# Narrow attentions: DMA issues spread over three queues, setups shortened, x loaded and stored in overlap

### What is the reference?

```python
# layer 0 attention (l0a): 16 heads x 8 channels, causal, slopes * distance added
q, k, v = (einsum('bld,ed->ble', x, W) + b for each of q, k, v), split into 16 heads
scores = einsum('bhqd,bhkd->bhqk', q, k) / sqrt(8) - slopes * |i - j|, causal
x = x + (softmax(scores) @ v) @ Wo + bo
# layer 2 attention (l2a): 16 heads x 16 channels (real and imaginary parts of 8), causal
scores = (q_r @ k_r + q_i @ k_i) / sqrt(8)
x = x + (softmax(scores) @ [v_r, v_i]) @ Wo
# order of the whole: l0a, norm, reglu, norm, wide attention, norm, quantised mlp, norm,
#                     l2a, norm, gated mlp, norm, chunked attention, norm, ternary mlp, norm
```

### What was edited?

In both narrow attentions, GpSimd issues the loads of the sums (slot 2) and of O (slot 3), ScalarE's queue issues the store of the reciprocals (slot 1, behind its second exponential), and VectorE computes the reciprocals one slot earlier (slot 0). SyncE keeps `store_qk`, `load_qk` and `load_inv`. In the setups the three zeroings of qz are done by GpSimd, VectorE and ScalarE, one each; the presets of vb move from the main block into the setup; the masks are built once for the whole program at the width in which they are used, instead of being copied in each narrow attention; ScalarE spreads the slopes. The load of x is issued by ScalarE at the start of the constants' block, and is waited for at the end of l0a's setup. The final norm stores its eight chunks as they are finished, instead of one store of all of x in a block behind it.

```diff
@@ unit_norm (out is given for the last one alone)
-                nc.vector.tensor_tensor(chunk(dst, n), chunk(src, n), chunk(rstd, n), ALU.mult)
+                nc.vector.tensor_tensor(chunk(dst, n), chunk(src, n), chunk(rstd, n), ALU.mult).then_inc(normalised, 1)
+        if out is not None:
+            @block.sync
+            def _(sp):
+                for n in range(CHUNKS):
+                    sp.wait_ge(normalised, n + 1)
+                    sp.dma_start(chunk(out, n), chunk(dst, n)).then_inc(stored, 16)
+                sp.wait_ge(stored, 16 * CHUNKS)
@@ narrow_attention, setup
                 @block.gpsimd
                 def _(pool):
-                    for b in range(QZ):
-                        nc.gpsimd.memset(qz[b][:, :, :].bitcast(FP32), 0.0).then_inc(zeros, 1)
+                    nc.gpsimd.memset(qz[0][:, :, :].bitcast(FP32), 0.0).then_inc(zeros, 1)
+                    for b in range(VB):
+                        nc.gpsimd.memset(vb[b][:, :, :, :], 0.0).then_inc(v_zeros, 1)
+                    pool.wait_ge(v_zeros, VB)
+                    for b in range(VB):
+                        nc.gpsimd.memset(vb[b][:, :, :, D:D + 1], 1.0)
+                @block.scalar
+                def _(act):
+                    nc.scalar.activation(qz[2][:, :, :].rearrange("p h x -> p (h x)"), c.ident[:, 0:1].to_broadcast([P, 16 * SEQ]),
+                                         ACT.Copy, scale=0.0).then_inc(zeros, 1)
+                    if a.biased:
+                        act.wait_ge(slope_ready, 2)
+                        nc.scalar.activation(slope_rows[:, :, :], slope[:, :].bitcast(FP32).unsqueeze(2).to_broadcast([2, 16, SEQ]),
+                                             ACT.Copy).then_inc(slope_ready, 1)
                 @block.vector
                 def _(dve):
-                    for half in range(2):
-                        nc.vector.tensor_copy(mask_q[:, 2 * half:2 * half + 2, :], c.mask_q[:, :, :])
-                        nc.vector.tensor_copy(mask_k[:, 2 * half:2 * half + 2, :], c.mask_k[:, :, :])
+                    nc.vector.memset(qz[1][:, :, :].bitcast(FP32), 0.0).then_inc(zeros, 1)
@@ narrow_attention, main block, ScalarE
+            def store_inv(i):
+                hold(act, inv_ready, i + 1)
+                hold(act, inv_loaded, 64 * (i - 1))
+                hold(act, inv_stored, 16 * i)
+                nc.scalar.dma_start(d_inv[i % 2], inv[i % 2][:, :]).then_inc(inv_stored, 16)
...
+                if s == 1 and live_batch(i - 3):
+                    store_inv(i - 3)
@@ VectorE
-                if s == 1 and live_batch(i - 3):
+                if s == 0 and live_batch(i - 3):
                     invert(i - 3)
@@ GpSimd
-            for b in range(VB):
-                nc.gpsimd.memset(vb[b][:, :, :, :], 0.0).then_inc(zeros, 1)
-            pool.wait_ge(zeros, VB)
-            for b in range(VB):
-                nc.gpsimd.memset(vb[b][:, :, :, D:D + 1], 1.0).then_inc(presets, 1)
+            def load_sums(i):
+                hold(pool, o_ready, 2 * (i + 1))
+                hold(pool, inv_ready, i - 1)
+                hold(pool, sums_loaded, 16 * i)
+                rows = o_raw[i % 2][:, :, :].rearrange("p g t -> p (g t)")
+                nc.gpsimd.dma_start(sums[i % 2][:, :], rows[D:P:32, :]).then_inc(sums_loaded, 16)
+            def load_o(i, heads):
+                hold(pool, o_ready, 2 * (i + 1))
+                hold(pool, on_ready, i - 1)
+                hold(pool, oc_loaded, 64 * i)
+                rows = o_raw[i % 2][:, :, :].rearrange("p g t -> p (g t)")
+                for h in heads:
+                    first = h % HG * 4 * D
+                    nc.gpsimd.dma_start(o_c[i % 2][first:first + 4 * D, h // HG, :], rows[32 * h:32 * h + D, :])\
+                        .then_inc(oc_loaded, 16)
...
+                if s == 2 and live_batch(i - 2):
+                    load_sums(i - 2)
+                if s == 3 and live_batch(i - 2):
+                    load_o(i - 2, (0, 1, 2, 3))
@@ SyncE
-            def load_o(i):
-                hold(sp, o_ready, 2 * (i + 1))
-                hold(sp, inv_ready, i - 1)
-                hold(sp, sums_loaded, 16 * i)
-                rows = o_raw[i % 2][:, :, :].rearrange("p g t -> p (g t)")
-                sp.dma_start(sums[i % 2][:, :], rows[D:P:32, :]).then_inc(sums_loaded, 16)
-                hold(sp, on_ready, i - 1)
-                hold(sp, oc_loaded, 64 * i)
-                for h in range(4):
-                    first = h % HG * 4 * D
-                    sp.dma_start(o_c[i % 2][first:first + 4 * D, h // HG, :], rows[32 * h:32 * h + D, :]).then_inc(oc_loaded, 16)
-            def store_inv(i):
...
                 if s == 0 and live_batch(i + 1):
                     store_qk(i + 1)
-                if s == 1 and live_batch(i - 3):
-                    store_inv(i - 3)
                 if s == 1 and live_batch(i + 1):
                     load_qk(i + 1)
                 if s == 3 and live_batch(i - 3):
                     load_inv(i - 3)
-                if s == 3 and live_batch(i - 2):
-                    load_o(i - 2)
@@ Constants
+                @block.scalar
+                def _(act):
+                    nc.scalar.dma_start(x[:, :], dram["x"]).then_inc(self.x_loaded, 16)
@@ program
-            def _(sp):
-                sp.dma_start(x[:, :], d["x"]).then_inc(x_loaded, 16)
-                sp.wait_ge(x_loaded, 16)
...
-            def _(sp):
-                sp.dma_start(out, x[:, :]).then_inc(stored, 16)
-                sp.wait_ge(stored, 16)
```

More of the change, by code:

```diff
@@ L173, in _, with unit_norm @@
                 nc.vector.tensor_tensor(chunk(dst, n), chunk(dst, n), chunk(rstd, n), ALU.mult)
-def unit_norm(nc, layer, c, src, dst, eps=0):
+def unit_norm(nc, layer, c, src, dst, eps=0, out=None):
     SLOTS, CHUNKS = 8, 8
@@ L184, in unit_norm @@
         rstd = k.sb("rstd", [P, TOKENS])
-        act_sq, dve_sq, var_done, ln_ready, rstd_ready = (
-            k.sem(n) for n in ("act_sq", "dve_sq", "var_done", "ln_ready", "rstd_ready"))
+        act_sq, dve_sq, var_done, ln_ready, rstd_ready, normalised, stored = (
+            k.sem(n) for n in ("act_sq", "dve_sq", "var_done", "ln_ready", "rstd_ready", "normalised", "stored"))
         block = stack.enter_context(k.block())
@@ L376, in score @@
                     nc.tensor.matmul(banks[hh].rearrange("p (b t) -> p b t", t=HALF)[:, 0:4:2, :], c.ident_b[:, :],
-                                     c.mask_q[:, :, :], start=True, stop=True, skip_group_check=True)
+                                     c.mask_q[:, 0:2, :], start=True, stop=True, skip_group_check=True)
                 for qb in range(2):
@@ L1610, in narrow_attention @@
     QZ, VB, PT = 3, 4, 3
-    PRESETS = 2 + VB
+    PRESETS = 2
     with ExitStack() as stack:
@@ L1618, in narrow_attention @@
         wo = k.sb("wo", [P, NC, P])
-        mask_q, mask_k = k.sb("mask_q", [P, 4, P], BF16), k.sb("mask_k", [P, 4, P], BF16)
         if a.biased:
@@ L1624, in narrow_attention @@
         kz = [k.sb(f"kz{b}", [P, NT, SEQ], F32R) for b in range(QZ)]
+        vb = [k.sb(f"vb{b}", [P, 2, 16, 32]) for b in range(VB)]
         with ExitStack() as staging:
@@ L1630, in narrow_attention @@
             wo_mean = ks.sb("wo_mean", [P, NC])
-            loaded, wo_loaded, high_ready, zeros, rows_loaded, centred = (
-                ks.sem(n) for n in ("loaded", "wo_loaded", "high_ready", "zeros", "rows_loaded", "centred"))
+            loaded, wo_loaded, high_ready, zeros, v_zeros, rows_loaded, centred = (
+                ks.sem(n) for n in ("loaded", "wo_loaded", "high_ready", "zeros", "v_zeros", "rows_loaded", "centred"))
             sources = [(sq_[:, :, :], w["wq"].rearrange("p (h r) -> p h r", h=16)),
@@ L1661, in _ @@
                     if a.biased:
+                        for b in range(QZ):
+                            for r in range(2):
+                                sp.dma_start(kz[b][BODY + r:BODY + r + 1, :, :].bitcast(FP32),
+                                             c.aug_x[2:3, :].bitcast(FP32).unsqueeze(1).to_broadcast([1, NT, SEQ])).then_inc(rows_loaded, 16)
                         sp.wait_ge(slope_ready, 3)
@@ L1665, in _ @@
                             sp.dma_start(qz[b][BODY:MAXED, :, :].bitcast(FP32), slope_rows[:, :, :].bitcast(FP32)).then_inc(rows_loaded, 16)
[L1666 to L1669, removed]
+                        n += 3 * QZ
+                        sp.wait_ge(c.x_loaded, 16)
                     sp.wait_ge(rows_loaded, 16 * n)
@@ L1674, in _ @@
                 def _(pool):
-                    for b in range(QZ):
-                        nc.gpsimd.memset(qz[b][:, :, :].bitcast(FP32), 0.0).then_inc(zeros, 1)
+                    nc.gpsimd.memset(qz[0][:, :, :].bitcast(FP32), 0.0).then_inc(zeros, 1)
[12 more added lines that the diff above has]
+                                             ACT.Copy).then_inc(slope_ready, 1)
                 @block.vector
                 def _(dve):
```

(78 more changed lines are left out.)

### What did one profiled run look like?

How to read it: one execution, slowest core, us unless ns; L and a number is a source line. 1 busy time by engine, 2 the same in 40 slices (tenths; PEclk the granted TensorE clock), 3 DMA queues, 4 the chain that set the end, 5 groups by cost and what they waited for, 6 DMA issues and landing times. The chain is left out here.

```text
span 4453.2 us, 83714 instructions
## 1 busy us (share of the span) xinstructions
PE 3964.0 (89%) x29915; PEld 3032.4 (68%) x30073; DVE 2548.0 (57%) x4319; ACT 2399.8 (54%) x5297; POOL 1242.9 (28%) x1311
## 2 busy tenths in 40 slices
PE   4999966999999999967799995999979999999967
PEld 3666633677777777734677773788857888888844
DVE  4666645455555555544465654554444676777755
ACT  1555543666666666654355554445444555555534
POOL 2222200343333433400233331000004554445500
PEclk9999988999999999989899997999988999999989
DMA  3444400000000000000577772000000000000000
GB/s 113 119 118 123 113 12 29 1 1 2 2 1 1 2 2 1 1 10 12 151 186 178 186 183 68 1 1 1 1 21 1 1 2 1 2 1 1 1 6 38
DMA packets 200327, 188.84 MB, mean 42 GB/s; under 512 B 37529, under 2 KB 196840, under 8 KB 199162
## 3 DMA queue, kind: packets, MB, share of 16 engines
q1 hardware_dynamic: 196864, 182.53, 15.8%
q10 hardware_dynamic: 3072, 1.05, 0.1%
HBM read 104.71 MB, written 63.96 MB: 38 GB/s over the span
## 5 line engine op out<-in xcount | busy, mean ns | idle before, releaser
L437 ACT ACTIVATE l1a_probs<-l1a_scores,l1a_top 128x128 f32<-128x128 f32 (+1 forms) x1024 | 423.5, 428 | 6.3 <-DVE l1a_top L480 6.3
L1923 ACT ACTIVATE l2a_pt<-l2a_s_t 128x512 f32<-128x512 f32 x384 | 229.7, 602 | 266.0 <-PE l2a_s_t L1796 266.0
L1923 ACT ACTIVATE l0a_pt<-l0a_s_t 128x512 f32<-128x512 f32 x384 | 229.7, 600 | 221.7 <-PE l0a_s_t L1796 220.2
L533 POOL TENSOR_TENSOR l1a_probs<-l1a_probs,l1a_inv 128x256 f32<-128x256 f32 x256 | 156.8, 613 | 684.9 <-DVE l1a_inv L486 684.9
L429 ACT ACTIVATE l1a_qk<-l1a_b_p 128x512 f32<-128x512 f32 x256 | 152.9, 597 | 306.2 <-PE l1a_b_p L348 306.2
L1566 POOL TENSOR_TENSOR l3a_raw<-l3a_raw,l3a_rms 128x1024 f32<-128x1024 f32 x64 | 184.7, 2905 | 391.1 <-DVE l3a_rms L1449 391.1
L535 POOL TENSOR_TENSOR l1a_probs<-l1a_probs,l1a_inv 128x512 f32<-128x512 f32 x256 | 266.2, 1040 | 0.0
L2080 POOL TENSOR_SCALAR_AFFINE_SELECT l2a_pt<-l2a_pt 128x512 f32<-128x512 f32 x256 | 162.4, 635 | 369.1 <-ACT l2a_pt L1923 369.0
L1561 POOL TENSOR_TENSOR l3a_sq<-l3a_raw 128x1024 f32<-128x1024 f32 x128 | 239.5, 1890 | 6.4 <-ACT l3a_raw L1374 6.4
L381 PE MATMUL l1a_scores<-l1a_qk 64*128 64x128 f32 (+1 forms) x2048 | 237.8, 351 | 0.0
L396 PE MATMUL l1a_b_o<-l1a_probs_t,l1a_vb 128*64 128x256 f32 (+1 forms) x2048 | 223.0, 338 | 4.3 <-DVE l1a_ot L499 3.8
(11 more groups left out here) (366 smaller groups left out, 10574.3 us busy)
## 6 DMA issues: line engine op xcount, KB each, us to landing
l2a_dqk<-l2a_qk SPq DMA_DIRECT2D x64, 512.0 KB, 4.2
l2a_qz<-l2a_dqk SPq DMA_DIRECT2D x192, 128.0 KB, 3.5
l2a_kz<-l2a_dqk SPq DMA_DIRECT2D x96, 256.0 KB, 4.4
l0a_qz<-l0a_dq SPq DMA_DIRECT2D x128, 96.0 KB
l0a_kz<-l0a_dk SPq DMA_DIRECT2D x32, 384.0 KB
l0a_dq<-l0a_qk SPq DMA_DIRECT2D x32, 256.0 KB, 2.4
l0a_dk<-l0a_qk SPq DMA_DIRECT2D x32, 256.0 KB, 2.7
l2a_o_c<-l2a_o_raw SPq DMA_DIRECT2D x128, 64.0 KB, 2.5
```

The lines of the kernel that those rows point to most:

```text
L437: last = nc.scalar.activation(probs[n % KEPT][:, hh, cols], scores[n % 2][:, hh * BANK + cols.start:hh * BANK + cols.stop], ACT.Exp, bias= ...
L533: nc.gpsimd.tensor_tensor(kept[:, :, 0:HALF], kept[:, :, 0:HALF], scale[:, 0, :].unsqueeze(2).to_broadcast([P, 2, HALF]), ALU.mult)
L1923: nc.scalar.activation(pt[m % PT][:, u, :, :], s_t[n % 2][:, :].rearrange("p (h t) -> p h t", h=4), ACT.Exp, scale=a.scale).then_inc(exp_r ...
```

### What were the times without the change?

| what | value |
|---|---|
| time, median of 3 runs (lowest, highest) | 4449.52 us (4449.11, 4461.7) |
| the profiled execution, its own time | 4454.92 us |
| its span in the profile | 4453.2 us |
| busy: PE, DVE, ACT, POOL | 89%, 57%, 54%, 28% |
| busy from 60 to 620 us (l0a): PE, DVE, ACT, POOL | 513.57, 326.70, 298.98, 143.83 us |
| the same from 2190 to 2780 us (l2a) | 505.19, 334.96, 301.04, 174.15 us |
| granted TensorE clock in these two stretches | 0.96 and 0.94 of full |
| busy share of the DMA engines in them | 0.40 and 0.68 |
| first load of l0a's setup after the load of x | issued at 19.55 us |

### What was predicted before the run?

TensorE sets the pace in the main loops, so only its waits count there; elsewhere each microsecond removed counts. Gains of 20 + 9 + 7 + 18 - 3 = 51 us from 4449.5 us gave 4398 us, range 4376 to 4426.

### Faster or slower?

The kernel now needs 3.0% more time.

The changed kernel takes 4582.86 us (median of 4 runs, 4577.34 to 4594.81) against 4451.44 us of the kernel before (4 runs): a ratio of 1.0298, 95% interval 1.0274 to 1.0322. It is 3% slower, where 1.2% faster was forecast. The profiled execution has a span of 4575.6 us against 4453.2 us.

The account below looks back on a forecast made before the run.

Parts of the forecast that it names:

- The start gains 20 us: Program start: first work on x moves from 46.15 us to near 26 us, as x's load overlaps constants and setup.
- l2a's setup gains 9 us: l2a's setup, from 2103.6 to 2122.2 us before, gets 9 us shorter, with three zeroings in a row becoming one.
- the end 7 us: End of the program: storing x in eight overlapped pieces instead of one store takes some 7 us off.
- l2a's waits for k (31.6 us) go: l2a's loop: without SyncE's 63 us wait and the issue of sums and O in front, q and k come early enough.
- Part of this becomes a wait for the row of maxima: l2a's loop: part of the 31.6 us saved becomes a wait for the maxima's load, left alone; 18 us gained.
- l0a's loop costs 3 us more: l0a's loop does not wait for k, so no gain; 3 us lost for five DMA issues per batch on GpSimd.
- The strongest way to a slower time: GpSimd's four issues in a row hold masks up 2 us in each of 64 batches: 4541 us; slower had chance 0.03.

### Why was the prediction wrong?

The forecast was 4398 us (4376 to 4426), the time 4583 us. The main cause: the redistribution of the DMA issues put GpSimd's four loads of O and the early 1 MB store of q and k in flight together, just ahead of the 16 KB load of the row of maxima that TensorE needs in every batch. That load went from 2.7 to 5.9 us in l2a (median; its first packet started 3.9 us after the issue instead of 1.4), TensorE's wait for it from 5 to 105 us, and the granted clock of l2a's loop from 0.97 to 0.87, which took 56 us more. Against the changed kernel, with nothing else different: GpSimd's loads of O issued two slots later, 4387 us; the store held until the maxima have landed, 4447 us; all issues back on SyncE, 4418 us. Either one without the other leaves the kernel at or below the time of before (4447 us); together they cost 196 us against the same kernel with the loads of O moved away.

Point by point:

- *The start gains 20 us.* It gained 11.9. The step "the 13 us for x overlap the constants and the setup" was over-sized: the constants' small loads now share the DMA engines with x, and the first use of them moved from 4.8 to 14.4 us. The rest of the setup got shorter as said (26.6 us from its first load to the first work on x before, 17.7 after).
- *l2a's setup gains 9 us, the end 7 us.* 7.7 and 7.5 us. With only these and the start changed, the kernel took 28 us less than the kernel before (4418.4 against 4446.5). Right in mechanism and nearly in size.
- *l2a's waits for k (31.6 us) go, because SyncE no longer stands before the store of the reciprocals and the issues of the sums and O.* The waits went: none is left but the first. Of the two reasons only the second holds. In the kernel before, with nothing changed but the store of q and k moved ahead of the issues of the sums and O, the waits for k fell to 5.1 us while SyncE still stood 37.6 us before the store of the reciprocals; with the store held back and SyncE freed of both, they were 48.7 us.
- *Part of this becomes a wait for the row of maxima, which the change leaves alone; 18 us gained.* This is the step that failed: the load of the maxima, put down as left alone, became TensorE's longest wait in l2a (from 5.2 to 104.7 us). The code of `load_tops` is untouched, but not what moves beside it. SyncE's slow issue of O had kept the store 2.9 us behind the load of the maxima, an order that no semaphore asks for. I counted queues as issue time only, and not the DMA engines under them, though their share was already 0.75 in l2a's loop. Instead of -18 us it was +124.
- *l0a's loop costs 3 us more, for the issues on GpSimd.* Wrong cause and size: +23.4 us, and TensorE's wait for the same load grew by as much, from 20 to 45 us (its median from 2.8 to 3.8 us). l0a moves less (DMA share 0.43), so it pays less.
- *The strongest way to a slower time: GpSimd's issues hold the masks up, 4541 us.* The size came within 42 us by luck, for the mechanism was another. Four issues took GpSimd 2.01 us, less than SyncE's 2.50, and no wait of TensorE is put down to a mask in either loop.

The Trainium skill, "DMA: Bandwidth & Descriptors", section "Queues, rings and completion order", says that each DMA engine goes round the queues that have work for it, and switches only between packets. By that rule a small load waits for its turn behind the packets of every other busy queue; the traces agree in direction (2.7 us with mostly O beside it, 3.3 us with the store, 5.9 us with store and GpSimd's queue), and how it comes to 5.9 stays open. The same section of the Trainium skill says that the increment of a DMA's semaphore lands only after every earlier write of that DMA engine, across its queues. By that rule large packets of a third queue could delay the signal of a load whose data is already there. In this case's traces that is not what costs: the last of the load's data and its last semaphore write start within 0.1 us of each other before and after the change (medians), and the data itself starts 2.5 us later.

The Trainium skill, "TensorE: Matmul & The Clock Gate", section "HAM oscillation — how this bites in real kernels", describes a kernel whose waits for DMA bring the clock down for the work after each of them. The trace agrees: in the batch looked at, 3.4 us of standing still, 1.4 us of work at 2.4 GHz, then 3.4 us at 1.2 GHz; over l2a's loop, matmuls longer by 56 us.

What stays open: how much of the delay beside the store comes from there being a third queue, and how much from the packets that GpSimd's queue makes (4 KB for 1 KB). With the loads of O issued just behind that of the maxima, it landed in 4.8 us with O on GpSimd's queue (4477 us in all) and in 3.8 us with O on ScalarE's own (4624 us, as ScalarE's exponentials came late), but the second also changed the order within the queue and the pace of issue.

### What carries over to other kernels?

A slow issuing queue is also a schedule. Before moving DMA issues off it, list which transfers its order kept apart, and find the small one that the busy engine waits for; then put the moved transfers where that one is not in flight. Here two slots later turned 3% slower into 1.5% faster. And price a new wait of TensorE at more than its length: here each idle microsecond beyond before came with 0.8 us of slower matmuls (56 for 68).

### What did the runs show of the hardware?

- GpSimd issued a load of O in 0.52 us in l2a (median of 128), SyncE in 0.59; but beside the store these loads landed in 4.5 us instead of 2.5, and their packets took twice as long per MB as the store's (22.2% for 0.21 MB, 54.4% for 1.05 MB). That factor goes with what moves beside them: over l2a's loop it was 2.0 in the changed kernel (9.5% for 8.15 MB, 50.8% for 85.56 MB) and 1.2 with the loads of O two slots later (7.7% for 8.15 MB, 68.1% for 84.83 MB).
- GpSimd's queue moved a load of O (64 KB) in packets of 4 KB, SyncE's queue in packets of 1 KB: 1976 packets between 2 and 8 KB in l2a's loop, and none before.
- The delays of a 16 KB load do not add: with the early store alone it landed in 3.3 us, with GpSimd's loads alone in 3.7, with both in 5.9, with neither in 2.7 (+0.6, +1.0, together +3.2 us).
- With a 4 MB load issued on another queue at the same time, the first cast that waits for seven small loads started at 14.4 us instead of 4.8.
- In the setups, VectorE's copies of 256 and casts of 128 or 256 columns took 3.5 to 3.7 us each while GpSimd zeroed a tile, and a cast of the same size 0.2 to 0.3 us otherwise. In the changed kernel, beside the four shorter zeroings of vb, l2a's first cast took 1.02 us, but in l0a's setup a scaling of 2x16 values took 2.66 us beside the same zeroings (0.21 us before, beside none).
